# A two-layer attention kernel: plain fp32 products and a reordered prologue in batch 0, an unsplit last output

**Profiler page.** One profiled execution on the slowest core, in us unless ns is written; L12 is line 12 of the kernel. 1 busy time (PEld: TensorE's weight loads), 2 busy tenths in 40 slices (PEclk: granted clock), 3 DMA queues, 4 the chain that ended last, 5 costly groups with the idle time before them and its releaser, 6 DMA issues.

```text
span 259.2 us, 8182 instructions
## 1 busy us (share of the span) xinstructions
PE 226.6 (87%) x3268; PEld 197.6 (76%) x3268; DVE 172.1 (66%) x502; ACT 131.6 (51%) x323; POOL 75.1 (29%) x99
## 2 busy tenths in 40 slices
PE   0687957996999989999999999999999999885684
PEld 0556945885889878989898989898988898774582
DVE  8689745246783677568755875587558755667563
ACT  2452036325556546546654666466636663744441
POOL 8171001503153305421542154224422442202100
PEclk9999798699999999999999999999999999999589
DMA  6912210013200330034003400340032003300002
GB/s 238 330 60 42 43 35 11 0 20 86 62 3 16 84 106 2 5 87 111 0 5 86 111 0 3 87 106 6 0 86 76 0 0 77 88 3 0 0 3 81
DMA packets 15982, 13.97 MB, mean 54 GB/s; under 512 B 3552, under 2 KB 15456, under 8 KB 15968
## 3 DMA queue, kind: packets, MB, share of 16 engines
q1 hardware_dynamic: 15152, 12.47, 18.1%
q10 hardware_dynamic: 816, 1.31, 1.5%
HBM read 7.47 MB, written 2.10 MB: 37 GB/s over the span
## 4 chain that ended last, share of the span: by engine, by line
PE 55%; issue 16%; DVE 10%; POOL 6%; SPq 5%; ACT 4%; DMA 1%; POOLq 1%; DVEq 0%
PE bank L866 38%; SPq L254 5%; PE bank L924 3%; PE bank L955 3%; POOL rstd L311 2%; PE bank L946 2%; DMA v_wide<-k_v 1%; PE bank L873 1%; DVE ident L552 1%; ACT kv L387 1%; POOL x1b L330 1%; POOL xt_lo L302 1%; PE bank L883 1%; DVE y_out L645 1%; PE bank L1122 1%
## 5 line engine op out<-in xcount | busy, mean ns | idle before, releaser
L311 POOL TENSOR_TENSOR rstd<-var_eps,minus_half 128x2 f32<-128x2 f32 x16 | 11.2, 702 | 105.5 <-DVE var_eps L581 105.5
L376 ACT ACTIVATE k_v<-bank 128x512 f32<-128x512 f32 x32 | 19.1, 598 | 36.3 <-PE bank L866 35.7
L387 ACT ACTIVATE kv<-bank,head_scale 128x256 f32<-128x256 f32 x64 | 25.1, 479 | 7.3 <-PE bank L924 7.3
L368 ACT ACTIVATE xn<-bank,nbias,rstd 128x256 f32<-128x256 f32 x30 | 15.3, 560 | 22.8 <-DVE nbias L586 22.8
L302 POOL TENSOR_TENSOR xt_lo<-xn,xn_hi 128x256 fp32r<-128x256 f32 x16 | 21.7, 1376 | 16.8 <-DVE xn_hi L590 16.8
L598 DVE TENSOR_TENSOR kv<-bank,block_mask 128x512 f32<-128x512 f32 x32 | 20.5, 683 | 3.6 <-PE bank L924 3.4
L924 PE MATMUL bank<-v_wide,k_v 64*32 64x128 f32 x1024 | 18.4, 273 | 4.8 <-issue 3.4
L946 PE MATMUL bank<-kv,q 64*32 64x128 f32 x1024 | 19.4, 280 | 2.8 <-ACT kv L387 1.1
L617 DVE TENSOR_TENSOR o_lo<-bank,o_hi 128x256 fp32r<-128x256 f32 x32 | 14.9, 510 | 10.1 <-ACT o_hi L402 10.1
L924 PEld LDWEIGHTS bank<-v_wide,k_v 64*32 64x32 f32 x1024 | 14.4, 105 | 6.7 <-issue 6.6
L866 PE MATMUL bank<-wout_hi,o_hi 128*128 128x256 f32 x64 | 18.7, 292 | 0.9 <-DVE o_lo L617 0.9
(11 more groups left out here) (208 smaller groups left out, 695.8 us busy)
## 6 DMA issues: line engine op xcount, KB each, us to landing
v_wide<-k_v SPq DMA_DIRECT2D x128, 32.0 KB, 2.0
x_in<-in_x_dram SPq DMA_DIRECT2D x8, 256.0 KB, 2.9
x_res<-in_x_dram SPq DMA_DIRECT2D x8, 256.0 KB, 2.8
out_dram<-y_out SPq DMA_DIRECT2D x7, 256.0 KB, 2.2
wqkv_in<-in_L_conv_w_qkv_dram ACTq DMA_DIRECT2D x1, 768.0 KB, 5.3
wqkv_in<-in_L_conv_w_qkv_dram SPq DMA_DIRECT2D x1, 768.0 KB, 7.4
wout_in<-in_L_conv_w_out_dram SPq DMA_DIRECT2D x2, 256.0 KB, 8.8
wl<-in_L_conv_Wo_dram ACTq DMA_DIRECT2D x1, 256.0 KB, 7.6
```

The costliest lines, as they stand in the source:

```text
L311: pool.tensor_tensor(rstd[k][:, :], var_eps[k][:, :], minus_half[:, :], ALU.pow).then_inc(rstd_ready[k], 1)
L368: last = act.activation(xn[k][:, c, :], norm_bank[k][:, c * TOKENS:(c + 1) * TOKENS], ACT.Identity, bias=nbias[k][:, c:c + 1], scale=rstd[ ...
L376: act.activation(k_v[:, axis, t, :, :].rearrange("p i d -> p (i d)"), src[:, :], ACT.Copy).then_inc(kv_taken, 1)
L387: last = act.activation(kv[axis][:, 1, :, :, :, head // 2, own].rearrange("p t c s e -> p (t c s) e"), kv_bank[1][:, :].rearrange("p (a e) ...
```

**Timings so far.**

- three runs: 260.81 us median (259.02 to 261.88)
- the profiled execution: 261.21 us, of which the span from first to last instruction is 259.2 us
- busy share of the span: PE 87%, PEld 76%, DVE 66%, ACT 51%, POOL 29%
- mean granted TensorE clock: 0.965 of full

**Computes.**

```python
# layer 0, once along each axis of the 16x16 grid (axis 0: columns, axis 1: rows)
q, k, v = split(gn(x) @ w_qkv)            # 16 heads of 16 channels
dots = einsum('bhie,bhje->bhij', q, k) * 256 ** -0.5     # no softmax
x = x + sum_over_axes(einsum('bhij,bhje->bhie', dots, v) @ w_out)
# layer 1: one head, softmax along rows and along columns, distances as a bias
q, k, v = (gn(x) @ W.T + b for W, b in ((Wq, bq), (Wk, bk), (Wv, bv)))
attn = softmax(q.kT - gw * dist(row)) + softmax(q.kT - gw * dist(column))
x = x + (attn @ v) @ Wo.T + bo
```

**Modification.**

**PE, prologue.** x is transposed per half as each half lands (`transpose_first`, into banks 0 and 3). The products of batch 0 are plain fp32 on the unsplit weights and the unsplit normalised x: `first_kv` and `first_q`. The g fold is cut in four and put between the statistics and the first projections. The other folds move into batch 0: `fold_columns` behind `queries(0, 1)`, `fold_row` behind `key_value(0, 0)`, `fold_values` around `group_variance(1, 0)`.

**DVE and ACT, prologue.** x of batch 0 is normalised half on ACT, half on DVE, and not split; DVE writes its column-ordered copy (into `attn`, as `xt_first`) in place of POOL's `turn(0)`. The weight splits come after. The scale of q is applied in `take_q`. Masks take four steps (`make_mask`); the third is made in batch 0, as are `take_columns`, the split of w_out (`low_out`, `high_out`) and of `wvo` (`low_values_weights`).

**POOL.** `v_wide` is cleared in eight memsets: four for axis 1 once `group_avg` is written, four for axis 0 after the first power.

**Loads.** x, Wq/Wk and both w_qkv are halved between the queues of SP and ACT, in the order they are needed. ACT issues four of the eight copies of v of batch 0, axis 1.

**SP, every batch.** `place_v(b+1, 0)` comes ahead of `next_residual(b+1)` instead of behind it.

**LAST.** `split_o(LAST, 1)` on DVE moves ahead of `mask_kv`. The output of axis 0 is transposed into banks 3 and 7, copied by ACT and DVE (one chunk each, no split) and multiplied in four plain fp32 matmuls with `wout_in`.

The core of the diff:

```diff
-            load_x(0)
-            sp.dma_start(wqkv_in[:, 1, :, :], w_qkv1.rearrange("(c p) n -> p c n", p=P)).then_inc(w_loaded[1], 16)
+            sp.dma_start(x_in[:, 0, :], x_dram[0, 0:P, :]).then_inc(x_loaded, 16)
+            sp.dma_start(wl1[:, 0, :, :], wq.rearrange("(c p) n -> p c n", p=P)).then_inc(qk_loaded, 16)
+            for axis, w in ((1, w_qkv1), (0, w_qkv0)):
+                sp.dma_start(wqkv_in[:, axis, 0, :], w[0:P, :]).then_inc(w_loaded[axis], 16)
...
                     place_v(b + 1, 1)
+                    place_v(b + 1, 0)
                     next_residual(b + 1)
-                    place_v(b + 1, 0)
...
-            pool.memset(v_wide[:, :, :, :, :], 0.0).then_inc(v_cleared, 1)
+            def clear(axis):
+                for t in range(TT):
+                    for n in range(0, NEAR, 2):
+                        last = pool.memset(v_wide[:, axis, t, n:n + 2, :], 0.0)
+                last.then_inc(v_cleared, 1)
+            pool.wait_ge(consts_ready, 1)
+            clear(1)
             inverse_root(0, 0)
-            turn(0)
+            clear(0)
...
+            high_q(1)
+            normalise_first()
+            high_kv(1)
+            high_q(0)
+            high_kv(0)
+            take_kv(0, 0)
+            high_fold(g_hi, 1)
+            take_kv(0, 1)
+            place_first()
+            take_kv(0, 2)
+            take_kv(0, 3)
...
+            coefficients(0, 0)
+            dve.tensor_scalar(xn[0][:, 1, :], first_bank[1][:, TOKENS:2 * TOKENS], rstd[0][:, 1:2], nbias[0][:, 1:2],
+                              ALU.mult, ALU.add).then_inc(first_half_ready, 1)
+            for c in (1, 0):
+                last = dve.tensor_copy(xt_first[:, c, :].rearrange("p (w h) -> p w h", w=SIDE), by_axis(xn[0][:, c, :], 0))
             low_qkv(1)
-            coefficients(0, 0)
-            split_xn(0, 0)
             low_qkv(0)
...
+            def first_kv(i):
+                plain(proj_bank[i][:, :], [(x_first[:, c, t * P:(t + 1) * P], wqkv_in[:, axis, c, DIM:3 * DIM]) for c in range(CC)]
+                      ).then_inc(kv_proj, 1)
...
+            for t in range(TT):
+                for c in range(CC):
+                    last = pe.matmul(last_y_bank[:, t * DIM:(t + 1) * DIM], o_last[:, c, t * P:(t + 1) * P], wout_in[:, 0, c, :],
+                                     start=False, stop=(t == TT - 1 and c == CC - 1))
```

More of the change, by code:

```diff
@@ new lines, in make_mask @@
+            def make_mask(i):
+                mask, width, along, mine, across, same = masks[i]
+                outside, dist = scratch[:, 0, 0:width], scratch[:, 1, 0:width]
+                const(dve.tensor_scalar(dist, ji[:, along, 0:width], mine, None, ALU.subtract))
+                dve.tensor_tensor(dist, dist, dist, ALU.mult)
+                const(dve.tensor_scalar(outside, ji[:, across, 0:width], same, -FAR, ALU.not_equal, ALU.mult))
+                const(dve.scalar_tensor_tensor(mask, dist, neg_gw[:, :], outside, ALU.mult, ALU.add))
@@ L1079, in project, with plain, transpose_first @@
                     project_q(b + 1, 1)
-            pe.wait_ge(consts_ready, 1)
-            transpose_x(0)
+                if not has_prev:
+                    pe.wait_ge(fold_split, 2)
+                    pe.wait_ge(r_split, 2)
+            def plain(dst, pairs):
+                for n, (a, b) in enumerate(pairs):
+                    last = pe.matmul(dst, a, b, start=(n == 0), stop=(n == len(pairs) - 1))
+                return last
+            def transpose_first():
+                pe.wait_ge(consts_ready, 1)
+                for t in range(TT):
+                    pe.wait_ge((x_loaded, x_half_loaded)[t], 16)
+                    for c in range(CC):
+                        last = pe.transpose(first_bank[c][:, c * TOKENS + t * P:c * TOKENS + (t + 1) * P],
+                                            x_in[:, t, c * P:(c + 1) * P], ident[:, :])
+                last.then_inc(xt_ready[0], 1)
@@ L1084, in _, with first_q @@
+            def first_q(i):
+                axis = 1 - i
+                x_first = xt_first if axis == 0 else xn[0]
+                for m in range(CC):
+                    last = plain(q_bank[i][:, m * TOKENS:(m + 1) * TOKENS],
+                                 [(wqkv_in[:, axis, c, m * P:(m + 1) * P], x_first[:, c, :]) for c in range(CC)])
+                last.then_inc(q_proj, 1)
+            transpose_first()
             group_mean(0, 0)
+            pe.wait_ge(qk_loaded, 2 * 16)
+            fold_g(0, 0)
@@ L1124, in _ @@
-            last.then_inc(fold_ready, 1)
-            pe.wait_ge(bias_step, 5)
-            pe.wait_ge(r_split, 2)
-            key_value(0, 1)
+            fold_g(0, 1)
+            fold_g(1, 0)
+            first_kv(0)
+            fold_g(1, 1).then_inc(fold_ready, 1)
+            for i in range(1, TILES):
+                first_kv(i)
+            transpose_wo()
+            first_q(0)
+            key_value(0, 1)
+            pe.wait_ge(q_taken, 1)
+            first_q(1)
             attention(0, False, True)
```

268 lines of the change are left out of this document (163 added, 105 removed).

**Estimate beforehand.** PE bounds the kernel from batch 1 on, so starting batch 1 earlier shortens it equally. Gains 10.85 + 0.55 + 0.4 + 1.6 = 13.4, less 0.6, give 12.8: 248.4 profiled, 248.0 beside the median, range 245.5 to 251.5.

**Effect.** Change in run time: -5.2%.

The changed kernel takes 247.02 us (median of four runs, 245.09 to 249.44) against 260.09 of the kernel before (four runs): a ratio of 0.948, 95% interval 0.943 to 0.954. The ratio goes by fast runs alone and leaves out the one of 249.44, over 1.5% above the fastest. The profiled execution took 246.82, with a span of 244.7. Predicted were 248.0 within 245.5 to 251.5.

The account below looks back on a forecast made before the run.

Parts of the forecast that it names:

- Start of the transposes, 3.6: Prologue: PE's transposes of x start at 3.6 instead of 6.40, with the memset behind group_avg and x landing earlier.
- first projection, 9.8: Prologue: batch 0's first projection starts at 9.8 instead of 15.68, a gain of 5.9.
- Queries, 23.2: Batch 0: queries start at 23.2 instead of 38.02, as waits and folds go while six tiles cost 1.4 more.
- open price: Prologue: the clock; 1.2 us of work at the lower level adds 0.6; bounds 0.6 less or 10.3 more.
- DVE's tie: Batch 0: DVE reaches mask_kv at 21.0, when PE's key_value ends too; whichever is late is paid in full.
- First projection of batch 1, 35.0: Batch 1's first projection at 35.0 instead of 45.85; stage grows from 7.83 to 11.8, net gain 10.85.
- Hidden by one us: Batch 0: SP's placement of v of axis 0 lands at 25.7, before PE comes to it at 26.8.
- Batch 1 on, 0.95: Loop: SP's earlier placement of axis 0 saves 0.55 in batch 2 and 0.4 in the last batch.
- Last batch, 1.6: Last batch: gain 1.6 from PE's idle 0.78 and 0.86 for o_lo of axis 1 and axis 0.
- DVE was not the bound: Rival, prologue: DVE becomes the bound, its weight splits slowed beside POOL; 2.7 come back, 250.7; chance 0.14.
- x was early: Rival, prologue: x lands no earlier, first projection moves to 11.3; 249.5, or 250 with late weights; chance 0.10.
- the low clock: Rivals: clock low through the prologue, +10.3, 258.3, chance 0.05; or through batch 0 as well, 267.5, chance 0.03.

Follow-up runs that it names:

- e4: Changed kernel with v_wide cleared in one memset at the start again, beside DVE's constants; 249.92 us, ratio 0.960.
- e6: Changed kernel with the weight split of axis 1 ahead of the coefficients again, on ACT its rounding ahead of the normalising; 251.04 us, ratio 0.962.
- e7: Changed kernel with both halves of batch 0's x in SP's queue, so ACT's queue begins with Wk; 248.03 us, ratio 0.952.
- e10: Changed kernel with split products in batch 0 again, POOL writing the column-ordered halves; 251.14 us, ratio 0.964.
- e8: Changed kernel with DVE's batch 0 list reordered: third mask behind split_o(0, 1), columns and w_out split behind batch 1's x split; 245.40 us, ratio 0.945.
- e9: e8 with PE's fold_columns and fold_row moved behind batch 1's group variance; 247.80 us, ratio 0.952.
- e3: Changed kernel with the whole last-batch change put back: axis 1 split behind the mask, axis 0 output split, twelve passes; 248.57 us, ratio 0.959.
- e1: Changed kernel with SP loading the residual ahead of the placement of v of axis 0 again; 247.82 us, ratio 0.954.
- e5: Kernel before with one edit alone: the memset of v_wide waits until group_avg is written; 258.60 us, ratio 0.993.

**Why the prediction was right.**

**Start of the transposes, 3.6** (3.55), and **first projection, 9.8** (9.88): right, and shown by e4 (2.71 when undone), e6 (3.28) and e7 (1.12). They overlap with each other and with e10, so their sum, over 10, is no sum of gains. The part of the folds is argued from the traces alone.

**Queries, 23.2** (23.85; 23.26 to 24.86 over four kernels alike to there). The open price was the rate of the first products. I put 0.6 on it; the first tile alone cost 0.6 to 1.9 over its later 1.88. The other tiles took 1.72, as worked out (start to start 1.71 for the second, 3.44 for the next two). What the prediction calls the lower level in the folds at 11.97 was read from durations, and the granted clock does not show it: it reads 1.00 from 11.97 to 15.60 of the kernel before, and over the first tile of every run that has one. So the price lies in the durations, and the granted clock is the wrong name for it. DVE's tie was none: it waited 0.64.

**First projection of batch 1, 35.0** (35.21). The stage was foreseen as 11.8 and took 11.36. By parts: mask and `low_out`, 2.0 to 2.3 in the prediction, 1.79 in e8; `fold_columns`, 2.1 ahead of the mean, has a price in e9's order only together with the placement of v. "Hidden by one us" for that placement was right (landed at about 26.6, needed at 27.48), but I did not turn it round: whatever stands ahead of `key_value(0, 0)` is partly free. That batch 0 would run at the lower clock was no price here, as e3 shows.

**Batch 1 on, 0.95** (2.66 from `scores` of batch 0 to those of batch 6, of which some 0.4 are DVE's order in the last batch, and 0.45 ahead of them). SP's order was put at 0.55 and 0.4 and measured 0.51 and 0.46 (e1). Not foreseen: the 0.45, where PE waited 0.84 and 1.21 and now 0.20; half a microsecond more in batch 2, where before PE waited 0.36 for `y_out` at 89.14; and 0.1 in each of six iterations. In the loop before, `y_out` on DVE starts 0.14 later within an iteration, and the projection of q behind it waits for it. e1 excludes the order on SP as the cause; e5, which has the loop of before, keeps 26.15. What shortens it is open, and so is the cause of the 0.45 and of the half microsecond.

**Last batch, 1.6** (0.81 for the plain product, 0.30 for the order: 1.1). The mis-sized term is the order: I took the 0.78 away and did not ask what the split pushes back. It pushes the mask, for which PE then waits 0.53.

So the sum of 13.4 lost 0.2 up to batch 1 and half a microsecond on the last batch, and won some 1.7 that I had not seen: 14.5, with 0.6 taken back that wasn't needed. The instants up to batch 1 were foreseen by their mechanism; that the whole came within a microsecond is in part luck, since unseen gains made up for overrated ones. Of the rivals none came: DVE was not the bound (its split took 1.21, after memsets that were over at 10.93), x was early, and the low clock came in batch 0, but cost less than I thought.

**What to carry to other kernels.**

Where a stretch has idle time, price an edit by the chain that ends each wait, and look behind every instruction that you pull forward for what it pushes back (the mask in the last batch), and ahead of every one that you push back for what it covered (`fold_columns` over the placement of v). A low granted clock in a stretch that waits on another engine costs little; the same clock under dense products costs in full. And a long operation on one engine can be the price of a short one on another: the 0.28 us constant behind a 3.62 us memset, the weight split beside strided copies.
